# Shared experts, projection and preparation of a batch moved into the head slots of the following batches

## The diff under test

One unrolled stage, `attend_and_share`, takes the place of `attend_groups` and of the first half of `mixture`. It has 64 slots, one for each head. Slot s of batch b also holds work of the batches before: the projection of batch b-1 (slots 1 to 4), its normalisation, transposes and logits (slots 6 to 11), and "units" of the shared expert. The shared expert is now of width 704, and its first products are made turned (features on the partitions, 512 tokens as columns): 12 up units of 12 matmuls of 512 columns for each batch, and 4 down units of 18. Its silu is made from ScalarE's Tanh, VectorE and GpSimd. What is left of batches 2 and 3 stands behind the last slot, together with choosing and placing the tokens. The exponentials go out in four pieces of 512 columns and not in two of 1024; each head is normalised in its own slot; q is made group by group.

The shared weights, the projection's weights, k and v come ready split from two bfloat16 arrays in DRAM, which the quantised stage now makes in 12 pieces (ScalarE the upper, GpSimd the lower part) from one array that the host lays out. The normed tokens go to DRAM and come back for the scatter. The weights of the first two routed experts are loaded as soon as the last head is done.

```diff
@@ quantised_ffn
+        @block.sync
+        def _(sp):
+            sp.wait_ge(s_wout, 4)
+            sp.dma_start(flat[:, PIECE:(PIECES + 1) * PIECE], io.whole).then_inc(s_in, 16)
+            for i in range(PIECES):
+                sp.wait_ge(s_lo, i + 1)
+                at = 2 * PIECE * i
+                for half, dram in enumerate((io.hi, io.lo)):
+                    sp.dma_start(dram[:, i * PIECE:(i + 1) * PIECE],
+                                 flat16[:, at + half * PIECE:at + (half + 1) * PIECE]).then_inc(s_out, 16)
...
-            with act.Fori(1, NT // 2 - 1) as j:
+            with act.Fori(2, NT // 2 - 1) as j:
                 for q in (1, 0):
                     step(2 * j + 2 - q, q)
+                    upper(2 * j - 1 - q)
@@ attend_groups -> attend_and_share
+        def wides(b, s):
+            n, m = b - 1, b - 2
+            one = [("project", n, s - 1)] if n >= 0 and 1 <= s < 5 else []
+            if m >= 0:
+                for at, units in ((0, (4,)), (5, (5,)), (6, (6, 7)), (7, (8, 9)), (8, (10, 11)), (9, (12,)), (10, (13,)), (11, (14,)), (12, (15,))):
+                    if s == at:
+                        one += [("unit", m, u) for u in units]
+            if n >= 0 and s >= 12:
+                one += [("unit", n, s - 12)]
+            return one
...
+            def unit(b, u, bank):
+                if u >= UPS:
+                    down(b, u - UPS, bank)
+                    return
+                m, half = divmod(u, 2)
+                r0, width = SC[m]
...
+                for a, lo in ((0, 0), (1, 0), (0, 1)):
+                    for j in range(DC):
+                        at = j * 2 * SHI + half * SHI + r0
+                        last = nc.tensor.matmul(bank[0:width, :], SU[:, lo, at:at + width], tTh[:, b % 2, a, j, :],
+                                                start=(n == 0), stop=(n == 3 * DC - 1))
+                        n += 1
...
+            def slot(n):      # TensorE
+                b, s, G, h = n // HEADS, n % HEADS, n // HPG, n % HPG
+                ahead, peak = n + 2 < NH, G + AHEAD < NG
+                work = wides(b, s)
+                for j in range(TB):
+                    if ahead:
+                        scores(n + 2, j)
+                    if peak:
+                        maximum(G + AHEAD, h, j)
+                    if j == 1:
+                        if h < 2 and G + 1 < NG:
+                            turn_max(G + 1, h)
+                        if h >= 2 and G + 3 < NG:
+                            turn_q(G + 3, h - 2)
+                        for w in work[0:1]:
+                            wide(*w, psW)
+                    elif j == 2:
+                        values(n, 0)
+                for i in range(1, TB):
+                    values(n, i)
+                if b and s < TB:
+                    turn_att(b - 1, s)
+                if b and 7 <= s < 7 + TB:
+                    prep(b - 1, s - 7)
+                if b and 8 <= s < 8 + TB:
+                    logits(b - 1, s - 8)
+                for w in work[1:]:
+                    wide(*w, psW)
...
+            act.activation(E[n % 3][:, j * CH:(j + 1) * CH], psS[q % 3][:], ACT.Exp, scale=HEAD_SCALE).then_inc(s_e, 1)
...
+            def slot(n):      # VectorE
+                if n + 1 < NH:
+                    lower_exps(n + 1)
+                if peak:
+                    maxima(G + AHEAD, h, 0)
+                    maxima(G + AHEAD, h, 1)
+                for done in finished(n):
+                    normalise(done)
+                if h == 0 and G + 3 < NG:
+                    norm_q(G + 3)
+                if b and s == 5:
+                    spreads(b - 1)
+                if b and 6 <= s < 6 + TB:
+                    normed(b - 1, s - 6)
+                if peak:
+                    maxima(G + AHEAD, h, 2)
+                for w in work[0:1]:
+                    read(*w)
+                if peak:
+                    maxima(G + AHEAD, h, 3)
+                    if h == HPG - 1:
+                        negative_maxima(G + AHEAD)
...
+            for u in range(UPS):      # TensorE, behind the last slot: batch 3's units
+                unit(last, u, (psW, psS[0], psS[1])[u % 3])
+            for i in range(TB):
+                down(last, i, (psW, psS[0], psS[1])[i % 3])
@@ mixture: what is left starts with the routed tiles
-            shared(0, 0, first=True)
-            shared(0, 1, first=True)
-            with pe.Fori(1, NT) as t:
-                shared(t, 0)
-                shared(t, 1)
             n = pairs(pe)
-            turn_x(0, 0, 1)
+            turn_x(0, 0, 1, first=True)
```

More of the change, by code:

```diff
@@ L29 @@
 IC = [(0, 128), (128, 128), (256, INTER - 256)]
-SHARED_STEPS = SHARED * NT
+SHI = SHARED * INTER
+SC = [(128 * m, min(128, SHI - 128 * m)) for m in range(-(-SHI // 128))]
+UAT = 0
+DAT = UAT + DC * 2 * SHI
+CAT = DAT + len(SC) * D
+KAT = CAT + DC * D
+VAT = KAT + B * S
+PIECES = 12
+PIECE = 1240
 MAX_TILES = 2 * B * S // P + NE
@@ L492, in weighted, with lower @@
                 pool.tensor_tensor(hw[:, q, :], hw[:, q, :], k.wnorm[:], ALU.mult).then_inc(s_hw, 1)
-            with pool.Fori(0, NT // 2) as j:
-                for q in range(2):
-                    weighted(2 * j + q, q)
+            def lower(i):
+                at = 2 * PIECE * i
+                pool.wait_ge(s_hi, i + 1)
+                pool.tensor_tensor(flat16[:, at + PIECE:at + 2 * PIECE], flat[:, PIECE * (i + 1):PIECE * (i + 2)],
+                                   flat16[:, at:at + PIECE], ALU.subtract).then_inc(s_lo, 1)
+            for s in range(NT):
+                weighted(s, s % 2)
+                if s >= FIRST + 1 and s - FIRST - 1 < PIECES:
+                    lower(s - FIRST - 1)
         @block.tensor
@@ new lines, in attend_and_share @@
+        route = KT[:].rearrange("p b g s -> p (b g s)").bitcast(F32)
+        ALL = NT * NE
+        prob, eq, one1, one2, rank, scan0 = (route[:, ALL * i:ALL * (i + 1)].rearrange("p (t e) -> p t e", e=NE) for i in range(6))
+        late = att[:].rearrange("p t d -> p (t d)")
+        scan = [scan0, late[:, 0:ALL].rearrange("p (t e) -> p t e", e=NE)]
+        both = late[:, ALL:3 * ALL // 2].bitcast(BF16).rearrange("p (t e) -> p t e", e=NE)
+        past = late[0:1, 512:512 + MAX_TILES * (NE - 1)].rearrange("p (m e) -> p m e", e=NE - 1)
@@ new lines, in attend_and_share @@
+        prio_i, prio = c.sb("prio_i", [P, NE], I32), c.sb("prio", [P, NE])
+        tile_i, tile = c.sb("tile_i", [1, MAX_TILES], I32), c.sb("tile", [1, MAX_TILES])
+        top, first = c.sb("top", [P, NT]), c.sb("first", [P, NT])
+        tiles = [c.sb(f"tiles{i}", [P, NE]) for i in range(3)]
+        base = c.sb("base", [P, NE])
+        dest = c.sb("dest", [P, 2, NT])
+        tab, total = c.sb("tab", [1, MAX_TILES]), c.sb("total", [1, 1])
+        psM = [c.ps(f"psM{i}", [P, S]) for i in range(2)]
@@ new lines, in attend_and_share @@
+        s_pv, s_raw, s_att = c.sem("pv_ps"), c.sem("pv_read"), c.sem("attention")
+        s_ah, s_th, s_tf = c.sem("aT_hi"), c.sem("tT_hi"), c.sem("tT_whole")
+        s_xb, s_tn = c.sem("bias_added"), c.sem("tn")
+        s_tst = [c.sem(f"tn_stored{i}") for i in range(2)]
+        s_lg_ps, s_lg = c.sem("logits_ps"), c.sem("logits")
+        s_sg, s_h, s_hh, s_hl = (c.sem(n) for n in ("tanh", "h", "h_hi", "h_lo"))
+        s_shift, s_ex, s_both, s_rank, s_dest = (c.sem(n) for n in ("shifted", "chances", "choices", "ranks_ps", "slots"))
@@ new lines, in _ @@
+            sp.wait_ge(s_pv, NH)
+            for e in range(2):
+                load_expert(sp, io, r, e, e)
+            for q in range(2):
+                sp.wait_ge(s_tst[q], 16 * NT // 2)
+            sp.wait_ge(s_w, w_at["project", B - 1, TB - 1][0])
+            for t in range(NT):
+                if t >= 4:
+                    sp.wait_ge(s_list[t % 4], 32 * (t // 4))
+                sp.dma_start(back[:, t % 4, :], io.tn[t * P:(t + 1) * P, :]).then_inc(s_back[t % 4], 16)
+            sp.wait_ge(s_w, len(w_at))
@@ new lines, in bias, with deviation, odd @@
+            def bias(b, i):
+                if i == 0:
+                    pool.wait_ge(s_qn, GROUPS * (b + 1))
+                pool.tensor_tensor(k.X[:, TB * b + i, :], k.X[:, TB * b + i, :], k.bc[:], ALU.add).then_inc(s_xb, 1)
+            def deviation(b):
+                pool.wait_ge(s_vpe, b + 2)
+                ts = slice(TB * b, TB * (b + 1))
+                pool.tensor_tensor(rstd[:, ts], vpe[:, ts], k.mhalf[:, ts], ALU.pow).then_inc(s_rstd, 1)
+            def odd(work):
+                for kind, b, u in work:
+                    if kind == "unit" and u < UPS:
+                        if u % 2:
+                            hidden(b, u // 2)
+                        elif u:
+                            hidden_lo(b, u // 2 - 1)
@@ L857, in _ @@
[L857 to L877, removed]
-                pool.wait_ge(s_gbc, 1)
+                pool.memset(V[i][:, :, :, HD:HD + 2], 1.0).then_inc(s_one, 1)
```

(170 more changed lines are left out.)

1418 lines of the change are left out of this document (671 added, 747 removed).

## The computation

```python
# layer 0: similarity attention, then a feed-forward part with quantised weights and activations
x = x + tanh(g_ffn[0]) * L0_ffn(layernorm(x), w_norm, w_gv, w_out)
# layer 1, attention: 16 heads of 32, 4 groups share k and v; k = v = ctx_512
scores = einsum('bghsd,bgtd->bghst', qh, kh) / sqrt(32)
out = einsum('bghst,bgtd->bghsd', softmax(scores), vh)
x = x + tanh(g_xattn[1]) * (out.reshape(b, s, 512) @ Wc.T + bc)
# layer 1, experts: t = layernorm(x), 2 of 16 routed experts of width 352, plus a shared one of 704
w, idx = top_k(softmax(t @ gate_w.T), 2)
y = sum over e of swiglu(t, w1[e], w3[e], w2[e]) * w_e
z = swiglu(t, sw1, sw3, sw2)      # swiglu(t,a,b,o) = (silu(t @ a.T) * (t @ b.T)) @ o.T
x = x + tanh(g_ffn[1]) * (y + z)
```

## Where the time went without the edit

| | |
|---|---|
| median of 3 executions | 1378.01 us (1377.73 to 1378.82) |
| span of the profiled execution | 1376.2 us |
| TensorE busy | 1055.2 us, 77% |
| VectorE busy | 834.8 us, 61% |
| ScalarE busy | 573.2 us, 42% |
| GpSimd busy | 508.5 us, 37% |
| moved by DMA | 126.83 MB |

### One profiled run, no edit

How to read it: one execution, slowest core, us unless ns; L and a number is a source line. 1 busy time by engine, 2 the same in 40 slices (tenths; PEclk the granted TensorE clock), 3 DMA queues, 4 the chain that set the end, 5 groups by cost and what they waited for, 6 DMA issues and landing times. The chain is left out here.

```text
span 1376.2 us, 22613 instructions
## 1 busy us (share of the span) xinstructions
PE 1055.2 (77%) x7550; PEld 606.3 (44%) x7551; DVE 834.8 (61%) x1449; ACT 573.2 (42%) x876; POOL 508.5 (37%) x325
## 2 busy tenths in 40 slices
PE   4640599999367777777787676999998999999920
PEld 2320244444134444544444343555555566555510
DVE  3898799998677989878876576222222222222225
ACT  1665366666357656565546142111112333333300
POOL 1100210010416748657676651740002522266236
PEclk8875799999669999979989778999999999999965
DMA  8211000000320029500000031530005644677348
GB/s 306 126 55 67 0 1 0 0 0 0 79 44 1 2 64 389 191 0 1 1 1 1 4 125 39 206 126 0 0 0 174 208 139 139 205 263 242 99 130 259
DMA packets 67155, 126.83 MB, mean 92 GB/s; under 512 B 5728, under 2 KB 26464, under 8 KB 66592
## 3 DMA queue, kind: packets, MB, share of 16 engines
q1 hardware_dynamic: 48640, 86.16, 18.2%
q10 hardware_dynamic: 13344, 23.21, 5.1%
q0 software_dynamic: 5120, 16.78, 3.7%
HBM read 82.09 MB, written 44.04 MB: 92 GB/s over the span
## 5 line engine op out<-in xcount | busy, mean ns | idle before, releaser
L871 POOL TENSOR_TENSOR gqa_E_lo<-gqa_E 128x1024 bf16<-128x1024 f32 (+1 forms) x128 | 196.4, 1565 | 133.5 <-ACT gqa_E L1087 133.5
L1414 POOL TENSOR_TENSOR moe_place<-moe_place 128x3840 bf16<-128x3840 f32 x18 | 118.5, 6585 | 276.7 <-DMA moe_place<-in_w2T 270.7
L1765 DVE TENSOR_TENSOR moe_hT<-moe_psH,moe_hT 128x256 bf16<-128x256 f32 x72 | 30.5, 424 | 244.8 <-ACT moe_hT L1616 244.8
L1184 DVE TENSOR_REDUCE gqa_mx<-gqa_psM 128x1 f32<-128x512 f32 x256 | 161.8, 681 | 24.4 <-PE gqa_psM L921 23.3
L1514 PE MATMUL moe_psY<-moe_place,moe_hT 128*128 (+3 forms) x648 | 159.3, 390 | 9.1 <-DVE moe_hT L1766 5.1
L921 PE MATMUL gqa_psM<-gqa_KT,gqa_QT 96*128 96x512 bf16 (+1 forms) x256 | 106.2, 421 | 42.2 <-DVE gqa_mx L1184 38.9
L1087 ACT ACTIVATE gqa_E<-gqa_psS 128x1024 f32<-128x1024 f32 x128 | 124.8, 1029 | 11.5 <-PE gqa_psS L944 10.7
L1611 ACT ACTIVATE moe_sg<-moe_psA 128x352 f32<-128x352 f32 x72 | 33.3, 463 | 213.4 <-PE moe_psA L1495 213.4
L514 PE MATMUL ffn_psG<-first_wgv,ffn_hqT 128*128 128x512 bf16 x512 | 118.1, 385 | 1.4 <-ACT ffn_hqT L569 1.4
L1514 PEld LDWEIGHTS moe_psY<-moe_place,moe_hT 128*128 128x128 bf16 (+1 forms) x648 | 63.3, 98 | 81.6 <-issue 15.5
L1197 DVE TENSOR_TENSOR gqa_E_lo<-gqa_E 128x640 bf16<-128x640 f32 x64 | 77.8, 1215 | 20.8 <-ACT gqa_E L1087 19.0
(11 more groups left out here) (243 smaller groups left out, 1999.9 us busy)
## 6 DMA issues: line engine op xcount, KB each, us to landing
tokens_sorted<-gqa_zeros SPq DMA_DIRECT2D x12, 1024.0 KB, 13.2
moe_place<-in_w1T SPq DMA_DIRECT2D x16, 704.0 KB, 4.7
moe_place<-in_w3T SPq DMA_DIRECT2D x16, 704.0 KB, 6.9
moe_xin<-tokens_sorted ACTq DMA_DIRECT2D x40, 256.0 KB, 2.7
experts_out<-moe_y ACTq DMA_DIRECT2D x40, 256.0 KB, 3.4
first_raw<-in_w_gvT SPq DMA_DIRECT2D x4, 2048.0 KB, 14.2
experts_out<-gqa_zeros SPq DMA_DIRECT2D x8, 1024.0 KB, 13.3
moe_place<-in_w2T SPq DMA_DIRECT2D x16, 512.0 KB, 8.0
```

What stands on the lines that cost most here:

```text
L871: pool.tensor_tensor(E_lo[h][:, c0:c1], E[h][:, c0:c1], E_hi[h][:, c0:c1], ALU.subtract).then_inc(s_elp, 1)
L1184: dve.tensor_reduce(mx[:, h, i:i + 1], psM[i % 2][:], AX.X, ALU.max, negate=True).then_inc(s_mx, 1)
L1414: pool.tensor_tensor(wlo[:, slot, 0:main], w[:, slot, 0:main], whi[:, slot, 0:main], ALU.subtract).then_inc(s_lo, 1)
```

## A guess before measuring

The prediction saw no engine full before; it took VectorE to bound batch 0 and TensorE batch 2. Its terms made 638 + 5 = 643 us instead of 672; taking 38 us off for padded slots, it said 1340 us, range 1300 to 1380.

## Measured

Run time went up by 3.2%.

| | before | after |
|---|---|---|
| median | 1377.87 us (4 executions, 1376.84 to 1378.82) | 1420.95 us (4 executions, 1419.91 to 1426.17) |
| span of the profiled execution | 1376.2 us | 1419.4 us |
| TensorE busy | 1055.2 us | 1070.4 us |
| VectorE busy | 834.8 us | 892.3 us |
| moved by DMA | 126.83 MB | 149.24 MB |

The changed kernel is slower: ratio 1.0319, 95% interval 1.03 to 1.0339. It lies outside the predicted range, on the other side of the kernel before.

What follows compares the result with a forecast made beforehand.

Steps and rivals of the forecast that it cites:

- the splitting beside the quantised layer costs 5 us: Quantised stage: splitting the weights there, where VectorE is nearly full, was to add 5 us.
- the scatter, 41 us as before, beside the last batch's 50 us of units; 134 us in all behind the last head: Behind the last head: remaining units and projection 65 us, choosing and placing 15, scatter 41 beside units 50; 128 with landings, start-up 6.
- 88, 110, 140 and 128 us for the four batches: Head loop: batch 0 VectorE's at 88 us, batch 1 110 with four units, batch 2 TensorE's at 140, batch 3 128.
- I take 38 us off, as I padded the slots: Whole kernel: forecast 38 us faster, because the slots were padded for waits that may not occur.
- it fills gaps: Head loop: units were to fill TensorE's gaps (busy 47.43 of 60 us before), so 48 slots take 378 us, not 480.
- The named way to end slower: Head slots: units delay scores ScalarE waits for, so work adds; 48 slots take 480 us, kernel near 1440; slower had chance 0.15.

## Looking back

### Why the prediction was wrong

The prediction said 1340 us, from 1378 before; measured were 1421.

**The main cause of the slowdown is two waits behind GpSimd, in two places where the change gave it new work.** With GpSimd's splitting of the weights moved to another moment of the same step of the quantised stage, the kernel took 1397.9 us; with three late chunks of the shared expert's hidden activation moved from GpSimd to VectorE, it took 1400.6; with both, 1377.0, the time of the kernel before (ratio 1.001, 0.9989 to 1.0031). So 23 and 20 us are the whole 43. What is shown by this is the loss. Why there is no gain beneath it is a second question, which the steps below answer in part.

The prediction's own sum promised 29 us less (643 us for 672), 1349 us; it then took 38 off instead of 29. Against that sum the quantised stage was 20 us over, the head loop 15, and the stretch behind the last head 36: 71 in all, which is what lies between 1349 and 1421.

**Step "the splitting beside the quantised layer costs 5 us": failed.** It was reckoned as added load on nearly full engines. The load costs nothing that can be measured; the moment does. GpSimd's subtraction of 2.54 us started within 40 ns of VectorE's tensor_scalar, which then took 2.8 us instead of 0.54, in eleven of the twelve cases (in five of them VectorE's start is recorded some 30 ns ahead of GpSimd's, and it waited all the same). The stage ended 25.3 us later. With the same work started 6 us earlier in the step, under VectorE's tensor_reduce, the tensor_scalar took 543 ns and the stage ended where it used to. The Trainium skill, SBUF — State Buffer, section "Who interferes with whom", says that VectorE and GpSimd share a pair of ports under an exclusive lock, that tensor_scalar can enter the mode that needs it, and that tensor_reduce never contends on trn2. By that rule this step should have been priced as a wait of up to a whole GpSimd instruction, and the trace agrees: 2.79 us against a GpSimd instruction that still had 2.51 us to run, and 2.29 us for the tensor_reduce with or without one beside it.

**Step "the scatter, 41 us as before, beside the last batch's 50 us of units; 134 us in all behind the last head": failed.** It took 170.1 us. The units and the scatter were added up as if they ran side by side, but both go through GpSimd in a fixed order: the hidden chunks 3 to 5 stood behind ten, eight and eight scatter issues of 1.27 us, and TensorE was idle for 7.5 and 23.6 us. With these chunks on VectorE, idle at that time, the down units ended 30 us earlier and the routed tiles began 18 us earlier. Most of what is left of the miss lies ahead of the scatter: its first issue came 93.6 us behind the last head, and as late in the kernel with both moves, where the sum had 65 + 15 = 80. Why is not shown.

**Step "88, 110, 140 and 128 us for the four batches": nearly right.** The batches took 95, 115, 146 and 125 us, 481 instead of 466. Batch 0, with nothing extra in it, was bounded by VectorE as said, but at 5.9 us a head instead of 5.5. The normalising of a head took 0.71 us of VectorE there (164 + 257 + 291 ns), but VectorE's share of the lower parts of the exponentials took 1.7 us a head where the sum had 1.2. Over 16 heads that is 8 us, about all that the batch was over:

```profile
L1478 DVE TENSOR_TENSOR routed_place<-routed_place 128x640 bf16<-128x640 f32 x16 | 27.3, 1708 | 1.1 <-PE mid_psO L954 1.1
```

With the maxima reading half of their columns, 17 us less for VectorE in batch 0, the batch fell by 15.7 us, so VectorE's bound there is shown; batches 1 to 3 fell by 10 us together, for 42 us spared. The setup was right: 38 us were said from 370 us on, and from the same point, now 395, it was 38.

**Step "I take 38 us off, as I padded the slots": failed.** That is nine more than the sum gave. There was no padding: the head loop came out 15 us over its sum.

**Step "it fills gaps": half right.** With the units' products taken out of the slots, some 102 us of TensorE at 0.23 us each, the head loop fell by 46.9 us: by 25 and 18 us in batches 2 and 3, for 46 us of products in each. So part of them ran in time that TensorE would have waited. But TensorE's idle time in the head loop was 74 us before and is 76 now, with more work in the loop, so the overlap gained no idle time of TensorE back. Without the units' products the loop still takes 433.5 us, where the old loop with its batch ends took 340.9. VectorE's busy time in it rose from 283 to 386 us, as each head is normalised in its slot, q is made there group by group, and the projection's, the preparation's and the experts' reads are there too. The sum counted VectorE's load in batch 0 only and TensorE's in the others. That was the right engine for batch 0, but in batches 1 and 2 VectorE is busy 89 and 77%, and without the units batch 2 keeps it busy 91%. The granted clock also fell in that run, from 0.95 to 0.85 and 0.77 in the last two batches, where a product of scores took 439 ns instead of 381, so at an unchanged clock the fall would most likely have been larger than 46.9 us.

**Why there is no gain once both waits are gone.** That kernel's head loop takes 484 us where the sum had 466, and the stretch behind it 148.5 instead of 134; the splitting costs nothing instead of 5. Together that is 28 us, and the sum had promised 29.

**The named way to end slower** (work adds instead of filling gaps, 1440 us) is near the measured time, but is not what happened: it needed 480 us in the last three batches, and they took 385.

Part of VectorE's extra time is waiting beside GpSimd. Added up over the head loop, what VectorE's instructions took beyond the shortest of their own line was 49 us before and is 89 us in the changed kernel, and of the 103 instructions that were over 15% longer than that shortest one 100 overlapped a GpSimd instruction (the other three were 0.03 us longer each). So of the 103 us by which VectorE's busy time rose some 40 are such waits and the rest is work. That sum was 25 us in batch 0 alone. No run moved these GpSimd instructions, so what the waits cost in kernel time is not shown.

### What to carry to other kernels

Before giving an idle engine new work, look at which instruction of the full engine it will stand beside, and in whose queue it will stand: here the same work cost 23 us at one moment of a step and nothing at another, and 20 us in one queue and nothing in another. To price an interleaving, write down every engine's load for each kind of slot, with the waits beside GpSimd in it: here one batch gave back 92% of what VectorE was spared and the next three 24% of it, and units of TensorE gave back 55% in one batch and 38% in another, at a lower granted clock. An average over such a loop says little. Total idle time of the engine that should gain, before and after (105 and 129 us here), tells at once whether an overlap worked.

### What the runs showed of the hardware

- VectorE's tensor_scalar of 128x512 float32 in SBUF takes 541 ns, and 2.78 to 2.85 us when GpSimd's 2.54 us subtraction starts within 40 ns of it, ahead or behind; it then ends 0.28 us after GpSimd's instruction (eleven cases). A tensor_reduce of 2048 float32 in SBUF takes 2.29 us with that subtraction beside it and 2.286 without. A tensor_scalar of one element per partition was issued 0.3 us before the subtraction's end and took its usual 0.15 us.
- An exponential of 512 columns takes 600 ns of ScalarE, one of 1024 took 1029: the halved pieces add 0.17 us to each 1024 columns.
- TensorE's granted clock in the first 16 heads was 0.98 before (426.4 to 492 us) and 0.80 after, with TensorE busy 76% of both windows; with the maxima halved it was 0.94, with TensorE busy 74%. VectorE was busy 97% of the changed kernel's window, so the clock probably did not set its length; no run held the clock fixed.
- With 444 products fewer in its head loop, TensorE's granted clock fell from 0.95 to 0.85 in the third batch, where it was busy 74% instead of 87%, and from 0.95 to 0.77 in the fourth (73% instead of 87%).
- Scatter issues on GpSimd follow each other every 1.27 us: 0.96 us busy and 0.30 us between, 32 of them in 40 us when nothing stands between them.
